# P and x1 transposed by DMA instead of TensorE, and the Q projection's contraction cut into two parts

### Which function is being tuned?

```python
q, k, v = jnp.split(x @ w_qkv.T + b_qkv, 3, axis=-1)
probs = softmax(q @ k.T / sqrt(2048))
x1 = layernorm(x + (probs @ v) @ w_out.T + b_out)
# the FFN's weights are 4-bit, dequantized in blocks of 64
x2 = relu(x1 @ w_up + b_up + x1 @ up_lora_a @ up_lora_b)
y  = layernorm(x1 + x2 @ w_down + b_down + x2 @ dn_lora_a @ dn_lora_b)
# x: 4 x 2048 x 2048, hidden size of the FFN 8192, rank 16
```

### What does the change do?

P and x1 are transposed by DMAs that SyncE issues, each a 128x2048 slab in bf16 into its place; TensorE's transposes, ScalarE's evictions of them and the identity are gone. All stages behind Q go on rotating over six banks. x lies in two tiles, one for each half of the rows; the second half is loaded later, behind the third panel of Wk.

Q's contraction (16 chunks) is cut into chunks 0 to 2 and chunks 3 to 15. The first part of all four panels is multiplied first, and ScalarE evicts its 32 groups with the bias to SBUF in f32; then come chunks 3 to 15, panel after panel, and VectorE adds both parts into qT. The rest of panel 0 is consumed as its chunks arrive, that of panel 1 in four pieces; the last piece (chunks 12 to 15) goes group by group.

```diff
+CA = 3
+PIECES = [(CA, 6), (6, 9), (9, 12), (12, DC)]
+
...
+    s_xa = sb("s_xa", DC * TO, BF16, X)
+    s_xb = sb("s_xb", DC * TO, BF16, X + 32 * KB)
+    s_qp = [sb(f"s_qp{g}", 512, F32, (X + 32 * KB if g < 16 else RB) + 2 * KB * (g % 16))
+            for g in range(32)]
...
-            for c in range(DC):
-                e.dma_start(xT[:, c, 0:TO], xt[:, c, 0:TO]).then_inc(d_fst[c], 16)
+            def chunk(c):
+                e.dma_start(xa[:, c, :], xt[:, c, 0:TO]).then_inc(d_fst[c], 16)
                 e.dma_start(ring[0][:, c, :], wq[0, :, c, :]).then_inc(d_fst[c], 16)
+
+            for c in range(CA):
+                chunk(c)
             for n in range(1, NP):
-                panel(wq, n, n)
-            e.dma_start(s_id[:, :], ident[:, :]).then_inc(d_idn, 16)
+                e.dma_start(ring[n][:, 0:CA, :], wq[n, :, 0:CA, :]).then_inc(d_wa[n], 16)
+            for c in range(CA, DC):
+                chunk(c)
+            for k, (c0, c1) in enumerate(PIECES):
+                e.dma_start(ring[1][:, c0:c1, :], wq[1, :, c0:c1, :]).then_inc(d_w1[k], 16)
+            for n in range(2, NP):
+                for c0, c1 in PIECES:
+                    e.dma_start(ring[n][:, c0:c1, :], wq[n, :, c0:c1, :]).then_inc(d_wb[n], 16)
             e.dma_start(s_adn[:, :], adn[:, :]).then_inc(d_adn, 16)
-            for k in range(4):
-                e.dma_start(xT[:, 4 * k:4 * k + 4, TO:T],
-                            xt[:, 4 * k:4 * k + 4, TO:T]).then_inc(d_xh, 16)
             for n in range(NP):
                 e.wait_ge(p_q, 8 * (n + 1))
                 panel(wk, n, n)
+                if n == 2:
+                    e.wait_ge(v_q, 16)
+                    for k in range(4):
+                        e.dma_start(xb[:, 4 * k:4 * k + 4, :],
+                                    xt[:, 4 * k:4 * k + 4, TO:T]).then_inc(d_xh, 16)
...
+            for n in range(NS):
+                e.wait_ge(v_nrm, n + 1)
+                e.dma_start_transpose(pT[:, :, n * 128:(n + 1) * 128], s_p[n % 2][:, :]).then_inc(d_tp[n % 2], 16)
...
+            for s in range(NS):
+                e.wait_ge(v_x1, s + 1)
+                e.dma_start_transpose(x1T[:, :, s * 128:(s + 1) * 128], s_x1b[s % 2][:, :]).then_inc(d_tx[s % 2], 16)
...
-            for c in range(DC):
+            def q_product(n, i, c, first, last):
+                return e.matmul(pb[i][:, :], ring[n][:, c, i // 2 * 128:i // 2 * 128 + 128],
+                                xa[:, c, i % 2 * 512:i % 2 * 512 + 512],
+                                start=(c == first), stop=(c == last))
+
+
+            for c in range(CA):
                 e.wait_ge(d_fst[c], 32)
-                for hh in range(4):
-                    for b in range(2):
-                        mm = e.matmul(pb[2 * hh + b][:, :], ring[0][:, c, hh * 128:hh * 128 + 128],
-                                      xT[:, c, b * 512:b * 512 + 512],
-                                      start=(c == 0), stop=(c == DC - 1))
-                        if c == DC - 1:
-                            mm.then_inc(p_q, 1)
+                for i in range(8):
+                    mm = q_product(0, i, c, 0, CA - 1)
+                    if c == CA - 1:
+                        mm.then_inc(p_qa, 1)
             for n in range(1, NP):
+                e.wait_ge(d_wa[n], 16)
+                for i in range(8):
+                    e.wait_ge(a_qa, 8 * (n - 1) + i + 1)
+                    for c in range(CA):
+                        mm = q_product(n, i, c, 0, CA - 1)
+                    mm.then_inc(p_qa, 1)
+
+            for k, (c0, c1) in enumerate(PIECES):
+                if k < 3:
+                    for c in range(c0, c1):
+                        e.wait_ge(d_fst[c], 32)
+                        for i in range(8):
+                            if c == CA:
+                                e.wait_ge(a_qa, 24 + i + 1)
+                            q_product(0, i, c, CA, DC - 1)
+                else:
+                    for c in range(c0, c1):
+                        e.wait_ge(d_fst[c], 32)
+                    for i in range(8):
+                        for c in range(c0, c1):
+                            mm = q_product(0, i, c, CA, DC - 1)
+                        mm.then_inc(p_q, 1)
+            for k, (c0, c1) in enumerate(PIECES):
+                e.wait_ge(d_w1[k], 16)
+                if k < 3:
+                    for c in range(c0, c1):
+                        for i in range(8):
+                            if c == CA:
+                                e.wait_ge(v_q, i + 1)
+                            q_product(1, i, c, CA, DC - 1)
+                else:
+                    for i in range(8):
+                        for c in range(c0, c1):
+                            mm = q_product(1, i, c, CA, DC - 1)
+                        mm.then_inc(p_q, 1)
+            for n in range(2, NP):
+                e.wait_ge(d_wb[n], 16 * len(PIECES))
+                for i in range(8):
+                    e.wait_ge(v_q, 8 * (n - 1) + i + 1)
+                    for c in range(CA, DC):
+                        mm = q_product(n, i, c, CA, DC - 1)
+                    mm.then_inc(p_q, 1)
+
+            for n in range(NP):
...
-            def transposes(n):
-                e.wait_ge(v_nrm, n + 1)
-                for j in range(2):
-                    if n > 0:
-                        e.wait_ge(a_tp, 2 * n - 1 + j)
-                    else:
-                        e.wait_ge(v_cq, 1)
-                    for k in range(8):
-                        tc = 8 * j + k
-                        mm = e.transpose(tb[j][:, k * 128:(k + 1) * 128],
-                                         s_p[n % 2][:, tc * 128:(tc + 1) * 128], s_id[:, :])
-                    mm.then_inc(p_tp, 1)
-
-            e.wait_ge(d_idn, 16)
             e.wait_ge(d_xh, 64)
...
                     mm.then_inc(p_s, 1)
-                    if k == 2 and n > 0:
-                        transposes(n - 1)
 
...
                 if n == 0:
-                    e.wait_ge(a_tp, 8)
                     for b in range(2):
-                        if b == 1:
-                            transposes(NS - 1)
-                            e.wait_ge(a_tp, 16)
+                        for t in d_tp:
+                            e.wait_ge(t, 32 * (b + 1))
...
                 e.wait_ge(v_o, 27 + b)
-                e.wait_ge(a_xt, 8 + 8 * b)
+                for t in d_tx:
+                    e.wait_ge(t, 32 * (b + 1))
...
             e.wait_ge(d_cst, 32)
-            e.wait_ge(v_cst, 2)
-            for c in range(DC):
-                for b in range(2):
-                    g = G_Q + 2 * c + b
-                    e.wait_ge(p_q, 2 * c + b + 1)
-                    e.activation(qT[:, c, b * 512:b * 512 + 512], pb[bank_of(g)][:, :], AF.Identity,
-                                 bias=s_bqkv[:, c:c + 1]).then_inc(a_ev, 1)
+            for g in range(32):
+                e.wait_ge(p_qa, g + 1)
+                e.activation(s_qp[g][:, :], pb[g % 8][:, :], AF.Identity,
+                             bias=s_bqkv[:, g // 2:g // 2 + 1]).then_inc(a_qa, 1)
...
-            def p_evict(n):
-                for j in range(2):
-                    e.wait_ge(p_tp, 2 * n + j + 1)
-                    e.activation(pT[:, 8 * j:8 * j + 8, n * 128:(n + 1) * 128], tb3[j],
-                                 AF.Copy).then_inc(a_tp, 1)
-
             for n in range(NS):
-                if n > 0:
-                    p_evict(n - 1)
                 e.wait_ge(v_sm, 5 * n + 3)
                 if n >= 2:
-                    e.wait_ge(p_tp, 2 * n - 2)
+                    e.wait_ge(d_tp[n % 2], 16 * (n // 2))
...
-                e.wait_ge(a_ev, G_Q + 2 * c + 2)
+                for b in range(2):
+                    g = 2 * c + b
+                    e.wait_ge(p_q, g + 1)
+                    e.wait_ge(a_qa, g + 1)
+                    e.tensor_add(qT[:, c, b * 512:b * 512 + 512], pb[g % 8][:, :],
+                                 s_qp[g][:, :]).then_inc(v_q, 1)
+            e.wait_ge(v_q, 2 * DC)
+            for c in range(DC):
...
             if s >= 2:
-                e.wait_ge(p_tx, 2 * s - 2)
+                e.wait_ge(d_tx[s % 2], 16 * (s // 2))
```

More of the change, by code:

```diff
@@ L24 @@
 RSQH = float(1.0 / np.sqrt(D))
-G_Q, G_G, G_S, G_X, G_C, G_O = 0, 32, 64, 96, 128, 160
+CA = 3
+PIECES = [(CA, 6), (6, 9), (9, 12), (12, DC)]
+G_G, G_S, G_X, G_C, G_O = 0, 32, 64, 96, 128
 def bank_of(g):
-    return g if g < 8 else (g - 8) % 6
-def freed_by(g):
-    return g - 8 if g < 14 else g - 6
+    return g % 6
 def px_group(c, b):
@@ L82, in build_program @@
     bdnl = dram("bdnl", [128, D], F32, kind="ExternalInput")
-    ident = dram("ident", [128, 128], F32, kind="ExternalInput")
     y = dram("y", [TO, D], F32, kind="ExternalOutput")
@@ L96, in build_program @@
     X, RR, RA, RB, RS, CO = 0, 64 * KB, 128 * KB, 160 * KB, 192 * KB, 200 * KB
-    s_xT = sb("s_xT", DC * T, BF16, X)
+    s_xa = sb("s_xa", DC * TO, BF16, X)
```

(123 more changed lines are left out.)

### What does the profiler show before the change?

The page is one execution under the profiler, slowest core; times in us unless marked ns, Lnnn a source line. Parts: engine busy times, 40 slices in busy tenths (PEclk is TensorE's granted clock), DMA queues, the critical chain, the costliest instruction groups (busy, mean ns, idle before and its releaser), DMA issues.

```text
span 1653.4 us, 19355 instructions; the slowest of 8 cores (1648.7 to 1653.4 us)
## 1 busy us (share of the span) xinstructions
PE 1609.8 (97%) x7760; PEld 726.8 (44%) x7760; DVE 648.4 (39%) x675; ACT 248.8 (15%) x388; POOL 68.2 (4%) x130
## 2 busy tenths in 40 slices
PE   6699999999999999999999999999999999999998
PEld 2244444444444444454444444444444444444443
DVE  0111001231300014736458554455455455554557
ACT  0211111322111110134001011010010010110112
POOL 6010100000010100000000000000000000000000
PEclk9899999999999999999999999999999999999999
DMA  9999363008545452133002011021020020110113
GB/s 142 166 167 151 57 97 52 1 1 243 88 65 88 65 88 50 39 83 91 19 26 71 13 53 44 13 65 44 2 82 26 26 70 13 52 39 14 33 52 153
DMA packets 37622, 109.31 MB, mean 66 GB/s; under 512 B 4384, under 2 KB 6432, under 8 KB 36256
## 3 DMA queue, kind: packets, MB, share of 16 engines
q0 software_dynamic: 19680, 55.58, 21.4%
q1 hardware_dynamic: 17856, 52.49, 10.1%
HBM read 155.25 MB, written 8.39 MB: 99 GB/s over the span
## 4 chain that ended last, share of the span: by engine, by line
PE 95%; DMA 2%; POOL 1%; ACT 0%; issue 0%; DVE 0%; ACTq 0%; DVEq 0%; POOLq 0%
PE pb L469 27%; PE pb L428 27%; PE pb L293 25%; PE pb L353 7%; PE pb L405 7%; DMA s_ring<-wq 2%; PE pb L444 1%; POOL s_xT L196 1%; POOL s_ring L197 1%; PE pb L460 0%; PE pb L390 0%; PE pb L416 0%; PE pb L473 0%; PE pb L338 0%; ACT s_acc L602 0%
## 5 line engine op out<-in xcount | busy, mean ns | idle before, releaser
L469 PE MATMUL pb<-s_dw,s_x 128*128 128x512 bf16 x2048 | 452.6, 381 | 2.9 <-ACT s_x L596 2.9
L428 PE MATMUL pb<-s_x1T,s_uw 128*128 128x512 bf16 x2048 | 449.4, 379 | 0.0
L469 PEld LDWEIGHTS pb<-s_dw,s_x 128*128 128x128 bf16 x2048 | 200.3, 98 | 248.6 <-issue 11.0
L428 PEld LDWEIGHTS pb<-s_x1T,s_uw 128*128 128x128 bf16 x2048 | 197.6, 98 | 240.9 <-issue 7.2
L751 DVE TENSOR_TENSOR s_acc<-pb,s_acc 128x512 f32<-128x512 f32 x224 | 153.9, 690 | 194.4 <-PE pb L469 194.2
L679 DVE SCALAR_TENSOR_TENSOR s_uw<-s_uq,s_su 128x2048 bf16<-128x2048 int8 x64 | 146.4, 2287 | 190.0 <-PE pb L444 183.9
L596 ACT ACTIVATE s_x<-pb,s_bu 128x512 bf16<-128x512 f32 x128 | 81.3, 685 | 752.1 <-PE pb L444 707.0
L696 DVE SCALAR_TENSOR_TENSOR s_dw<-s_dq,s_sd 128x2048 bf16<-128x2048 int8 x64 | 145.8, 2282 | 5.5 <-DMA s_sd<-sd 5.5
L293 PE MATMUL pb<-s_pT,s_ring 128*128 128x512 bf16 x512 | 110.8, 379 | 1.9 <-ACT s_pT L538 1.9
L353 PE MATMUL pb<-s_xT,s_gT 128*128 128x512 bf16 x512 | 111.8, 379 | 0.0
L405 PE MATMUL pb<-s_ring,s_ctx 128*128 128x512 bf16 x512 | 111.5, 379 | 0.0
(11 more groups left out here) (77 smaller groups left out, 545.5 us busy)
## 6 DMA issues: line engine op xcount, KB each, us to landing
s_uq<-wu SPq DMA_DIRECT2D x64, 256.0 KB, 2.7
s_dq<-wd SPq DMA_DIRECT2D x32, 512.0 KB, 3.7
s_ring<-wk POOLq DMA_DIRECT2D x16, 512.0 KB, 33.6
s_ring<-xn POOLq DMA_DIRECT2D x16, 512.0 KB, 12.0
s_acc<-xr SPq DMA_DIRECT2D x8, 1024.0 KB, 16.7
s_ring<-wv POOLq DMA_DIRECT2D x16, 512.0 KB, 11.8
s_ring<-wo POOLq DMA_DIRECT2D x16, 512.0 KB, 11.8
y<-s_acc SPq DMA_DIRECT2D x16, 512.0 KB, 3.0
```

The costliest lines, as they stand in the source:

```text
L428: mm = e.matmul(pb[g % 4][:, :], uw[u % 4][:, c, :], x1T[:, c, b * 512:b * 512 + 512], start=(c == 0), stop=(g % 4 == 3 and c == DC - 1))
L469: mm = e.matmul(pb[bank][:, :], x2[:, i, s * 128:(s + 1) * 128], dt[:, i, :], start=(i == 0), stop=(i == GS - 1 and g < NG - 1))
```

### What were the times without the change?

| what | value |
|---|---|
| time, median of 3 runs | 1653.41 us (1653.07 to 1654.85) |
| time of the profiled execution, and its span | 1654.92 us, 1653.4 us |
| TensorE matmul busy | 1609.8 us, 97% |
| VectorE, ScalarE busy | 648.4 us (39%), 248.8 us (15%) |
| what DMA moved in the first four of 40 slices (41.3 us each) | 142, 166, 167, 151 GB/s |
| DMA engines' busy share in these slices, tenths | 9, 9, 9, 9 |
| eviction of a 128x512 group of Q on ScalarE (L526) | 691 ns each |
| addition of a 128x512 PSUM group on VectorE (L715) | 690 ns each |

### Did it help?

New time over old: 0.9895, so faster.

The changed kernel takes 1637.18 us (median of five executions) against 1653.41 us. One of the five took 1764.86 us with one die at a lower clock, and the ratio of the others to the kernel before is 0.9895, with a 95% interval of 0.9883 to 0.9908. It is faster by 1.0%, not by the 2.1% of the forecast.

A forecast was written before the change was run, and what follows sets the result against it. TensorE was taken to bound the kernel, busy for 97% of the span. From 1653 us, 17 us in Q and 18 us for transposes came off and 1 us of new waits was added: 1619 us, range 1610 to 1632.

The forecast's parts named there:

- 17 us of gain in Q: In Q, products on the first chunks fill TensorE's early idle time; Q ends at 126 to 129 us, before near 145.
- 18 us for TensorE's transposes: TensorE sheds 8.5 and 8.4 us of transposes and the 1.9 us wait for P's last slab.
- 1 us of new waits: Waits for transposing DMAs of P and x1, put at 1 to 2 us if these land like plain transfers; 1 in the sum.
- a plain 512 KB transfer on a quiet queue: Price for each transposing DMA of a P or x1 slab: a plain 512 KB transfer lands in 3.7 us.
- the landing of the last chunk of panel 0: In Q, the last chunk lands at 7.5 MB or 51 us, after TensorE waits some 3 us.
- the lower clock: In Q, a possible clock dip after the wait for the last chunk: Q ends at 129 us instead of 126.
- the wait for P's last slab: TensorE's 1.9 us wait goes: the slab is hidden by four groups (13.8 us) less its softmax.
- The way to the other side: Transposing DMAs take 14 us a slab; x1's queue holds first `up` blocks some 70 us, ending at 1690 us; slower 0.07.

The follow-up runs named there:

- the Q part alone: Changed kernel with P and x1 transposed on TensorE and evicted by ScalarE again, as in the kernel before; 1641.64 us, ratio 0.9921 to the kernel before.

### Why was the prediction wrong?

- The direction and the mechanism were right: TensorE bounds the kernel, and the change takes work and waits from it. The forecast was 1619 us, with a range of 1610 to 1632, and the measured time 1637.2. The forecast added up 17 us of gain in Q, 18 us for TensorE's transposes and 1 us of new waits, 34 us in all. On the slowest core the stages show 12.5 us, 16.6 us and 12.8 us, which leaves 16.4 us.
- The step that failed is the price of the new waits, "1 or 2 us". I priced a transposing DMA from a plain 512 KB transfer on a quiet queue, 3.7 us, and that was nearly right alone: the median is 4.3 us. I did not ask what else is on the DMA engines when the last slabs of x1 come. When O's last group is done, GpSimd issues three loads for the FFN that cast f32 to bf16 (1.25 MB as bf16), and the slab issued at about the same moment lands after up to 21.7 us instead of 4.3. `t1`, the product of the transposed x1 with the LoRA matrix, waits for the last slab: TensorE stands 10.2 us before its second half and runs that mostly at half clock (granted 0.57), 6.2 us instead of 3.6, so 12.8 us on the slowest core. With these loads held until x1 was transposed, and nothing else changed, the worst slab landed in 6.1 us, the wait was gone, and the kernel took 1625.1 us instead of 1637.2. This collision is the main cause of the measured outcome: the change removes 29 us on the slowest core and gives 13 back here.
- The two source buffers of x1 are a smaller part of it. With four of them VectorE waited for none, but the DMAs still landed late (21.1 us), up to 7.4 us of wait stayed, and the time was 1632.2 us, 5.0 us less. Without the loads' collision the two buffers cost nothing: no core waited for x1 then.
- The Trainium skill, "DMA: Bandwidth & Descriptors", section "Issuing engines are not separate DMA queues", says that DMAs of all issuers run on the same 16 engines and interleave. The trace agrees: SyncE's slab went from 4.3 to 21.7 us when GpSimd's loads came. Its section "Queues, rings and completion order" says that an engine takes turns between queues by whole packets. The trace fits this: the sixteen slabs of 512 KB bring 33184 more packets under 512 B than before (about 256 B each), and from 692 to 700 us the slabs' queue moved 257 packets but only 0.07 MB, the loads' queue 138 packets and 0.44 MB; alone, the slabs moved 1.91 MB in 12 us. That the size of the packets sets the 21.7 us is argued from this, as no run changed it.
- Q's gain was taken as 17 us and measured 12.5 by the stages of one core, and 11.8 us as the time saved with the Q part alone (1641.6 us). The mechanism was right, TensorE working on the first chunks of all panels while the rest comes. The mis-sized term is the landing of the last chunk of panel 0. I put it at 51 us, the time at which 7.5 MB are moved at the rates of the profile before (142 GB/s, then 166), and it came at 56.4. The rate was nearly right: by the windows 7.5 MB had been moved by some 52 us. Wrong was to take these for the bytes that the last chunk needs: by 56.3 us 8.2 MB had been moved, so that later pieces had passed it. With the later panels held back until that chunk was in (1632.4 us), the products that wait for it started 2.2 us earlier and G, the stage behind Q, 3.5 us. The rest is a tail: in that kernel 7.5 MB had been moved by 51 us, and the last bytes came at 54, with the DMA engines at 0.19 of their time; its cause stays open. The kernel before had shown the same: the 8.4 MB that its panel 1 needed had been moved by 57 us, and the panel started at 60.9. The wait of 5.6 us also brought the lower clock (granted 0.50 from 56.4 to 62.4 us), which cost about 3 us (77.3 us for 344 products that take 74.4 at full clock); that had been forecast as possible.
- The Trainium skill, "DMA: Bandwidth & Descriptors", section "Two DMAs through the same engine are not ordered", says that nothing orders DMAs across the 16 engines. The 8.2 MB moved when 7.5 were needed agree with it.
- The transposes' own worth was nearly right: forecast 18 us with the wait for P's last slab, measured 6.3 in the scores, 3.0 in P x, 5.7 in O, and 1.8 (two slabs of 0.89) inside the `up` blocks, 16.6 in all before rounding. The last slab of P was hidden as forecast: no wait for it is left.
- The way to the other side that I named ahead was transposing DMAs of 14 us each, which queue up and hold the first `up` blocks for 70 us, to 1690 us. The 14 us were assumed, not read from a row, and it did not come to this: slabs took that long only beside the three loads, and the queue cleared after them.

### What carries over to other kernels?

When work moves from a compute engine to DMA, price it by what else is in flight at that moment, not by the quiet transfer: list every DMA whose release falls into the same stretch, those of other issuers too. Loads that are not needed soon belong behind the DMA that the next product waits for; here two waits on GpSimd were worth 12 us. And if a chain depends on the last of many transfers, the time at which so many bytes are moved is not the time at which the last of them lands: here the two were some 4 us apart, and keeping later transfers from being issued beside it gave 2.2 us of that back.

### What did the runs show of the hardware that was not expected?

- A transposing DMA of a 128x2048 bf16 slab, SBUF to SBUF, landed in 4.2 to 4.4 us (medians), against 3.7 to 3.9 us for a plain load of 512 KB. Beside 1.25 MB of loads that cast f32 to bf16 the slowest slab took 14.7 to 15.7 us on the four even cores and 20.2 to 21.7 on the four odd ones. The loads suffered as well: the down scales landed in 17.1 us, against 10.1 before. Why odd cores fare worse was not tried.
- Two queues of very different packets share the engines unevenly: from 692 to 700 us the slabs' queue moved 257 packets in 0.07 MB and the loads' queue 138 packets in 0.44 MB.
- SyncE's queue can be held by such DMAs: while the earlier ones had not landed, issuing one took up to 16.3 us in the changed kernel and 15.3 us with four buffers, against a median of 2 us, so later DMAs on that queue wait although their data are ready.
- DMA can have moved as many bytes as a chain of transfers needs, and its last transfer lands up to 3 us later: with the later panels held back, the engines were busy for 0.19 of the time from 51 to 54 us while TensorE waited for the last chunk.
- A short wait need not cost clock: after 2.9 us the second half of `t1` ran at full clock on core 2 (16 products in 3.61 us), after 10.2 us on core 5 it ran mostly at the lower one (6.18 us). In the kernel before, the same 2.9 us in front of `down` brought a dip on core 1 (13 products in 5.71 us, granted clock 0.50) and none on core 5 (64 in 13.97 us).
